# Selective scan: where ScalarE evicts the output projection, and in which groups the squares, the root and the softplus tail are issued

## The chip, the cores and the metric

The program runs on one core of one Trainium2 chip. The metric is the device time in microseconds (us) of that core, from one execution of the whole four-layer program. The kernel before took 2534.01 us, the median of 3 runs (2528.68 to 2546.3).

## The reference, cut to what matters

The program applies four layers to 32 sequences of 256 tokens with 128 features, each as `x = x + layernorm(layer(layernorm(x)))`. Only the third layer, a selective scan (a Mamba-like state space layer), is touched:

```
xv    = silu(causal_conv4(x @ W_in) + conv_b)               # 256 inner channels
dt, B, C = split(xv @ W_x, [8, 16, 16])
delta = softplus(dt @ W_dt + b_dt)
h[t]  = exp(delta[t] * A) * h[t-1] + delta[t] * B[t] * xv[t]   # 256 channels x 16 states
y     = sum over states of h * C  +  xv * D
out   = y @ W_out            # then x + layernorm(out)
```

Softplus is computed stably from `pre = dt @ W_dt + b_dt`: `delta = relu(pre) + ln(1 + e) + (e - ((1 + e) - 1))` with `e = exp(-|pre|)`, where the last term is what the rounding of `1 + e` lost. The layernorm that ends the layer needs only a sum of squares, since W_out is centred beforehand: `rstd = exp(-0.5 * ln(ssq / 128 + eps))`.

## The kernel before, in words

`scan_layer` handles the sequences in 16 pairs (512 columns each). It is a software pipeline over steps k = 0 to 19: in step k the features of pair k are made (flag `a`: transposes, convolution, silu, dt, `pre`), the softplus and B and C of pair k-1 are finished (flag `b`), the states of pair k-2 are scanned (flag `states`), the result of pair k-3 is projected (flag `o`), and the rest of pair k-4 is normalised, added and stored (flag `fin`). Steps 5 to 14 are a register loop of two steps per turn; the others are written out. Every engine runs its own list in program order, and semaphores order the engines against each other.

The states of one pair are 256 channels by 16 states, in 16 **groups** n = 0 to 15 of 128 partitions by 2 x 512 columns. One group is:

- TensorE `u_row(n)` (L1538) spreads delta*xv over the states into one of two PSUM double banks `BD`, and `d_row(n)` (L1552) spreads delta into `DL`.
- ScalarE `decays(n)` (L1666, two instructions) makes exp(delta*A) from `DL`.
- VectorE `drive(n)` (L1761) multiplies `BD` by B in place, and `scan(n)` (L1770) runs the recurrence into `h`.
- GpSimd `product(n)` (L1788) multiplies `h` by C into `hc`.
- TensorE `y_quad(i)` (L1567) sums the states of two groups into PSUM bank `Y`.

`u_row(n + 2)` waits until scan n has ended, as it overwrites the `BD` bank that this scan reads. In TensorE's list each turn n issues `u_row(n + 2)`, `d_row(n + 3)`, on odd n a `y_quad`, and then a piece of other work. All that other work goes through one PSUM bank, `G`: transposes of the next input at n = 0 (L1598), B and C projections at n = 1 and 2 (L1582), convolution at n = 3 to 8, dt at n = 10, `pre` at n = 12 and 13 (L1636), and the output projection at n = 14 (L1648). So each piece waits for the engine that empties `G`. The transposes at n = 0 wait for ScalarE's copy of the output projection out of `G`, and the B projection at n = 1 for ScalarE's copy of the transposes:

```
elif / if n == 0 and a:  pe.wait_ge(s["w_ob"], k - 3)      # L1596, before the transposes
elif n == 1 and b:       pe.wait_ge(s["a_xt"], k + 1)      # L1603, before the B projection
```

ScalarE's list around the end of a step is, before the change: turn 14: `decays(17)`, Exp (L1731), 1 + e (L1733); turn 15: `decays(18)`, Ln (L1736), (1 + e) - 1 (L1738, `one_up`, raises `a_back`), Relu (L1739, raises `a_relu`), the copy of the projection into `w_ob` (L1743), four squares with accumulated sums (L1746); then, in the next step, turn 0: `decays(3)`, the copy of the transposes into `xpad` (L1679); turn 1: `decays(4)`, `b_rep` (L1683), the small Ln and Exp of the root (L1687, L1689); turn 2: `decays(5)`, `c_rep` (L1695); turn 3: `decays(6)`, four scalings into `w_on` (L1700). Two table loads stand at turn 8 (L1710, L1713) and none elsewhere in the loop.

GpSimd's list has, besides 16 products per step: at n = 1 the lost part (L1795), n = 2 its sum with the logarithm (L1798), n = 4 `delta` (L1803), n = 6 `u_in` (L1807), n = 8 the residual sum into `w_y3` (L1812). TensorE reads the new `delta` from turn 13 and the new `u_in` from turn 14. SyncE loads the next inputs, moves `xv` to `xvs`, stores `w_y3` and loads `w_y2`; its waits name `a_t`, `a_silu`, `n_skip` and `w_y3`.

Of the kernel before, what the change touches and what calls it, by code (L numbers as in the profile page):

```python
# [22 lines left out]
ACT = mybir.ActivationFunctionType  # L23
# [8 lines left out]
TS = STEP // P  # L32
# [1394 lines left out]
def scan_layer(nc, d, c, psum):  # L1427
# [13 lines left out]
    with ExitStack() as ctx:  # L1441
# [14 lines left out]
        pre = sb("f_pre", [P, DHV, STEP])  # L1456
        mag = sb("f_mag", [P, DHV, STEP])
        one_up = sb("f_one_up", [P, DHV, STEP])
# [17 lines left out]
        ob = sb("w_ob", [P, TS, D])  # L1476
        on = sb("w_on", [P, TS, D])
        y3 = sb("w_y3", [P, TS, D])
        square = sb("w_square", [P, TS, D])
        ssq = sb("w_ssq", [P, TS])  # L1480
# [4 lines left out]
        DL, Y, G = [psum[:, n * 512:(n + 1) * 512] for n in (4, 5)], psum[:, 6 * 512:7 * 512], psum[:, 7 * 512:8 * 512]  # L1485
# [8 lines left out]
        def since(eng, sem, count):  # L1494

            if not isinstance(count, int) or count > 0:
                eng.wait_ge(sem, count)
# [155 lines left out]
        def act_step(act, k, half, p, a, b, states, o, fin):  # L1653
            q, u = 1 - p, k - 2
            first = u * NS

            def decays(n):

                if not (states if n < NS else b):
                    return  # L1660
                since(act, s["n_h"], first + n - 3)
                hf, r, st = group(n)
                for i in range(2):
                    g = 4 * (st + i) + r
                    act.wait_ge(s["n_d"], 2 * first + (2 * n + i + 1))
                    act.activation(decay[n % 4][:, i, :, 1:], seq(DL[i])[:, :, 1:], ACT.Exp,  # L1666
                                   scale=c["neg_a_r"][:, hf, g:g + 1]).then_inc(s["n_da"], 1)

            def states_out(hf, pair_no, par):

                act.wait_ge(s["n_y"], 8 * pair_no + 4 * hf + 4)
                since(act, s["w_proj"], pair_no - 1)
                act.activation(yt[par][:, hf, :], Y, ACT.Copy).then_inc(s["n_yt"], 1)

            for n in range(NS):
                decays(n + 3)
                if n == 0 and a:
                    act.wait_ge(s["a_t"], k + 1)
                    act.activation(xpad[:, :, TAPS - 1:], seq(G), ACT.Copy).then_inc(s["a_xt"], 1)  # L1679
                if n == 1 and b:  # L1680
                    act.wait_ge(s["b_br"], k)
                    since(act, s["n_dbx"], NS * k - 2 * NS)
                    act.activation(b_rep[q][:, :], G, ACT.Copy).then_inc(s["b_b"], 1)  # L1683
                if n == 1 and fin:

                    act.wait_ge(s["w_sq"], k - 3)
                    act.activation(ln_w[:, :], ssq[:, :], ACT.Ln, bias=EPS, scale=1.0 / D).then_inc(s["w_ln"], 1)  # L1687
                    act.wait_ge(s["w_ln"], k - 3)
                    act.activation(rs_w[:, :], ln_w[:, :], ACT.Exp, scale=-0.5).then_inc(s["w_rs"], 1)  # L1689
                if n == 4 and o:  # L1690
                    states_out(1, k - 3, q)
                if n == 2 and b:
                    act.wait_ge(s["b_cr"], k)
                    since(act, s["n_hc"], NS * k - 2 * NS)
                    act.activation(c_rep[q][:, :], G, ACT.Copy).then_inc(s["b_c"], 1)  # L1695
                if n == 3 and fin:
                    act.wait_ge(s["w_rs"], k - 3)
                    since(act, s["w_y3"], k - 4)
                    for j in range(TS):
                        last = act.activation(on[:, j, :], ob[:, j, :], ACT.Identity, scale=rs_w[:, j:j + 1])  # L1700
                    last.then_inc(s["w_on"], 1)
                if n == 5 and a:
                    act.wait_ge(s["a_conv"], 2 * k + 1)
                    act.activation(xc[:, :], G, ACT.Copy).then_inc(s["a_xc"], 1)  # L1704
                if n == 8 and a:

                    act.wait_ge(s["a_xc"], k + 1)
                    since(act, v_in[p], 16 * half)
                    since(act, s["b_u"], k - 1)
                    act.activation(xv[p][:, 0, :], xc[:, :], ACT.Silu, bias=c["conv_b"][:, 0:1])  # L1710
                    act.wait_ge(s["a_conv"], 2 * k + 2)
                    act.activation(xv[p][:, 1, :], G, ACT.Silu, bias=c["conv_b"][:, 1:2]).then_inc(s["a_silu"], 1)
                    act.preload_act_table_set(EXP_LN)  # L1713
                if n == 11 and a:
                    act.wait_ge(s["a_ssm"], k + 1)
                    act.activation(dtr[:, :], G[0:DR, :], ACT.Copy).then_inc(s["a_dtr"], 1)
                if n == 12 and states:
                    states_out(0, u, p)
                if n in (12, 13) and a:

                    hf = n - 12
                    act.wait_ge(s["a_dt"], 2 * k + (hf + 1))
                    if hf == 0:
                        since(act, s["b_delta"], k)
                    act.activation(pre[:, hf, :], G, ACT.Identity, bias=c["b_dt"][:, hf:hf + 1]).then_inc(s["a_pre"], 1)
                if n == 13 and a:
                    act.wait_ge(s["a_pre"], 2 * k + 2)
                    act.activation(mag[:, :, :], pre[:, :, :], ACT.Abs).then_inc(s["a_abs"], 1)
                if n == 14 and a:
                    act.wait_ge(s["a_abs"], k + 1)  # L1730
                    act.activation(mag[:, :, :], mag[:, :, :], ACT.Exp, scale=-1.0).then_inc(s["a_exp"], 1)  # L1731
                    act.wait_ge(s["a_exp"], k + 1)
                    act.activation(one_up[:, :, :], mag[:, :, :], ACT.Identity, bias=1.0).then_inc(s["a_u1"], 1)  # L1733
                if n == 15 and a:
                    act.wait_ge(s["a_u1"], k + 1)
                    act.activation(log[:, :, :], one_up[:, :, :], ACT.Ln).then_inc(s["a_log"], 1)  # L1736
                    act.wait_ge(s["a_log"], k + 1)
                    act.activation(one_up[:, :, :], one_up[:, :, :], ACT.Identity, bias=-1.0).then_inc(s["a_back"], 1)  # L1738
                    act.activation(pre[:, :, :], pre[:, :, :], ACT.Relu).then_inc(s["a_relu"], 1)  # L1739
                if n == 15 and o:  # L1740
                    act.wait_ge(s["w_proj"], k - 2)
                    since(act, s["w_on"], k - 3)
                    act.activation(ob.rearrange("p j d -> p (j d)"), G, ACT.Copy).then_inc(s["w_ob"], 1)  # L1743
                    act.wait_ge(s["w_ob"], k - 2)
                    for j in range(TS):
                        last = act.activation(square[:, j, :], ob[:, j, :], ACT.Square, accum_out=ssq[:, j:j + 1])  # L1746
                    last.then_inc(s["w_sq"], 1)


        def dve_step(dve, k, half, p, a, b, states, o, fin):  # L1750
# [27 lines left out]
        def pool_step(pool, k, half, p, a, b, states, o, fin):  # L1778
# [11 lines left out]

            for n in range(NS):
                product(n)
                if n == 1 and b:
                    pool.wait_ge(s["a_back"], k)
                    pool.tensor_tensor(mag[:, :, :], mag[:, :, :], one_up[:, :, :], ALU.subtract).then_inc(s["a_lost"], 1)  # L1795
                elif n == 2 and b:
                    pool.wait_ge(s["a_lost"], k)
                    pool.tensor_tensor(log[:, :, :], log[:, :, :], mag[:, :, :], ALU.add).then_inc(s["a_soft"], 1)  # L1798
                elif n == 4 and b:
                    pool.wait_ge(s["a_soft"], k)  # L1800
                    pool.wait_ge(s["a_relu"], k)
                    since(pool, s["n_d"], 2 * NS * (k - 2))
                    pool.tensor_tensor(delta[q][:, :, :], pre[:, :, :], log[:, :, :], ALU.add).then_inc(s["b_delta"], 1)  # L1803
                elif n == 6 and b:
                    pool.wait_ge(s["b_delta"], k)
                    since(pool, s["n_u"], NS * (k - 2))
                    pool.tensor_tensor(u_in[q][:, :, :], delta[q][:, :, :], xv[q][:, :, :], ALU.mult).then_inc(s["b_u"], 1)  # L1807
                elif n == 8 and fin:
                    pool.wait_ge(s["w_on"], k - 3)
                    pool.wait_ge(s["w_y2_loaded"], 16 * k - 48)  # L1810
                    since(pool, s["w_stored"], 16 * k - 64)
                    pool.tensor_tensor(y3[:, :, :], on[:, :, :], y2r[:, :, :], ALU.add).then_inc(s["w_y3"], 1)  # L1812
# [674 lines left out]
```

## Time and profile before

| | us |
|---|---|
| median of 3 runs | 2534.01 |
| profiled execution, device time | 2526.28 |
| its span, first to last instruction | 2524.5 |
| first scan starts, last scan ends | 1304.5, 2284.6 |
| mean granted TensorE clock over the span | 0.88 of full speed |

The span is the time from the first to the last instruction of the profiled execution; 1.8 us lie around it. The scan layer's recurrence fills the stretch from 1304.5 to 2284.6 us, 980.1 us. Times in the trace count from the span's start. In the views below a row gives the engine, the line of the kernel, the operation and the tiles; idle time before an instruction stands in brackets with the engine, tile and line that ended it.

### The profile page before, as it was taken

The numbers are of one execution on the slowest core, as the hardware profiler recorded it, in microseconds if no ns is written. First come the engines' busy times: TensorE is split into PE (matmuls) and PEld (weight loads), VectorE is DVE, ScalarE is ACT, GpSimd is POOL, SyncE is SP. The second block draws the span as 40 slices with busy tenths as digits, with TensorE's granted clock in tenths as the row PEclk, the third lists the DMA queues.
The fourth block names the chain that finished last, engine by engine and source line by source line (L and its number), as shares of the span: only waits on it lengthen the run. The fifth ranks groups of instructions, "written<-read, shape, count | busy, mean of one in ns | idle before, by whom it ended". The sixth has DMA issues, their size and how long they took to land. (4 is left out here: it accounts for less than half of the span.)

```text
span 2524.5 us, 40082 instructions
## 1 busy us (share of the span) xinstructions
PE 1984.2 (79%) x12634; PEld 995.4 (39%) x12661; DVE 1729.6 (69%) x3563; ACT 1500.9 (59%) x2916; POOL 1104.6 (44%) x702
## 2 busy tenths in 40 slices
PE   2687887887787775399379898888888888865997
PEld 0354554454444443399332222222222222212443
DVE  4556666565656523277339888888888888895786
ACT  1576666676666642277255566556655665544876
POOL 1121122222112200278448777777777777762000
PEclk8899999999999976699679888889988998877999
DMA  3010000010000000122100000000000000003432
GB/s 141 9 30 22 23 23 26 23 39 23 22 22 23 26 14 9 50 74 80 63 25 17 9 22 21 21 21 21 21 21 21 21 21 17 18 16 85 96 94 73
DMA packets 98865, 88.51 MB, mean 35 GB/s; under 512 B 8417, under 2 KB 85393, under 8 KB 98337
## 3 DMA queue, kind: packets, MB, share of 16 engines
q1 hardware_dynamic: 91936, 68.52, 9.5%
q0 software_dynamic: 6784, 18.10, 2.1%
q8 instruction: 87, 1.43, 0.2%
q14 instruction: 58, 0.47, 0.1%
HBM read 38.01 MB, written 27.61 MB: 26 GB/s over the span
## 5 line engine op out<-in xcount | busy, mean ns | idle before, releaser
L1788 POOL TENSOR_TENSOR hc<-h,c_rep 128x1024 f32<-128x1024 f32 x256 | 603.4, 2358 | 243.4 <-DVE h L1770 233.7
L1770 DVE TENSOR_TENSOR_SCAN h<-decay,bank 128x1024 f32<-128x1024 f32 x256 | 585.4, 2287 | 30.4 <-DVE bank L1761 9.5
L1666 ACT ACTIVATE decay<-bank,neg_a_r 128x510 f32<-128x510 f32 x512 | 322.6, 680 | 278.8 <-PE bank L1552 277.6
L1538 PE MATMUL bank<-u_in,sel_rows 32*128 32x512 f32 x1024 | 331.6, 699 | 98.7 <-DVE h L1770 98.7
L1761 DVE TENSOR_TENSOR bank<-bank,b_rep 128x1024 f32<-128x1024 f32 x256 | 309.8, 1210 | 125.3 <-PE bank L1538 74.0
L1552 PE MATMUL bank<-delta,sel_rows 32*128 32x512 f32 x1024 | 360.8, 710 | 1.1 <-ACT decay L1666 1.1
L662 ACT ACTIVATE es<-bank 128x384 f32<-128x384 f32 x512 | 210.0, 501 | 124.5 <-PE bank L467 124.5
L1011 POOL DMA_INDIRECT rows_in_dram<-row,idx x64 | 66.5, 1039 | 428.9 <-DVE row L954 414.3
L1538 PEld LDWEIGHTS bank<-u_in,sel_rows 32*128 32x128 f32 x1024 | 89.5, 198 | 299.1 <-DVE h L1770 218.7
L442 PE MATMUL bank<-xt,w_a 128*128 128x512 f32 x224 | 140.8, 722 | 67.5 <-DVE rot_b L820 32.5
L1567 PE MATMUL bank<-hc,y_sel 128*32 128x512 f32 x1024 | 158.5, 697 | 0.0
L1574 PE MATMUL bank<-xpad,w_conv 128*128 128x512 f32 x256 | 132.1, 632 | 2.9 <-ACT xc L1704 1.4
L481 PE MATMUL bank<-es,v_a 128*32 128x256 f32 x1024 | 89.6, 422 | 39.9 <-DVE o_tok L812 38.6
L1552 PEld LDWEIGHTS bank<-delta,sel_rows 32*128 32x128 f32 x1024 | 110.6, 201 | 24.9 <-ACT decay L1666 22.9
L2378 POOL DMA_DIRECT2D out_dram<-r_res x16 | 12.2, 760 | 210.1 <-DVE r_res L2249 210.1
L501 PE MATMUL bank<-h_t,w_a 128*128 128x512 f32 x128 | 85.4, 754 | 17.1 <-ACT g L685 13.8
L459 PE MATMUL bank<-q_t,k_m 32*128 32x256 f32 x1024 | 92.1, 429 | 0.0
L1582 PE MATMUL bank<-xv,w_bc 128*128 128x512 f32 x128 | 85.1, 801 | 6.8 <-ACT xpad L1679 6.1
L493 PE MATMUL bank<-consts,avs 128*128 128x128 f32 x256 | 41.9, 286 | 57.3 <-ACT avs L668 57.3
L991 POOL TENSOR_TENSOR x1b<-x,rows 128x512 f32<-128x512 f32 x16 | 20.2, 1264 | 146.3 <-DVE pneg L851 146.3
L442 PEld LDWEIGHTS bank<-xt,w_a 128*128 128x128 f32 x224 | 42.3, 219 | 105.8 <-DVE rot_b L820 36.2
L1004 POOL TENSOR_TENSOR mag<-mag,one_up 128x512 f32<-128x512 f32 x16 | 20.6, 1286 | 139.6 <-ACT one_up L725 139.6
(334 smaller groups left out, 4205.5 us busy)
## 6 DMA issues: line engine op xcount, KB each, us to landing
r_tw<-r_o_t SPq DMA_DIRECT2D x96, 128.0 KB, 2.3
xvs<-xv SPq DMA_DIRECT2D x16, 512.0 KB, 2.9
xs<-rows_in_dram SPq DMA_DIRECT2D x72, 68.0 KB
w<-in_w_dram SPq DMA_DIRECT2D x2, 2048.0 KB
x_in<-in_x_dram SPq DMA_DIRECT2D x16, 256.0 KB
xlb_dram<-xl SPq DMA_DIRECT2D x16, 256.0 KB
xlb_m<-xlb_dram SPq DMA_DIRECT2D x16, 256.0 KB
x_m<-in_x_dram SPq DMA_DIRECT2D x16, 256.0 KB
```

The lines of the kernel that those rows point to most:

```text
L442: pe.matmul(bank[:, :], weight, xt[p][:, :], start=True, stop=True).then_inc(sem, 1)
L459: pe.matmul(RING[st][:, 0:T], kk[:, 0:P], qq, start=True, stop=True, tile_position=(32 * st, 0))
L481: pe.matmul(dst[:, col:col + T], v_a[par][:, 2 * b, HS * st + v, :], e[:, 0:T], start=True, stop=True, tile_position=(0, 32 * st))
L662: last = act.activation(es[(n % 2) * HS + st][:, :], RING[st][:, 0:3 * P], ACT.Exp, scale=DH ** -0.5)
L1538: last = pe.matmul(BD[n % 2][:, i * STEP:(i + 1) * STEP], sel[at:at + 32, r, :], u_in[p if n < NS else q][at:at + 32, hf, :], start=True, ...
L1552: pe.matmul(DL[i], sel[at:at + 32, r, :], delta[p if n < NS else q][at:at + 32, hf, :], start=True, stop=True, tile_position=(at, 0)).then ...
L1567: last = pe.matmul(Y[32 * st:32 * st + 32, :], c["y_sel"][:, r, :], hc[(2 * i + st // 2) % RING][:, st % 2, :], start=False, stop=r == 3, ...
L1574: last = pe.matmul(seq(G), c["w_conv"][:, tap, hf * P:(hf + 1) * P], xpad[:, :, tap:tap + T], start=tap == 0, stop=tap == TAPS - 1)
L1666: act.activation(decay[n % 4][:, i, :, 1:], seq(DL[i])[:, :, 1:], ACT.Exp, scale=c["neg_a_r"][:, hf, g:g + 1]).then_inc(s["n_da"], 1)
L1761: dve.tensor_tensor(pair_of(BD[n % 2]), pair_of(BD[n % 2]), b_rep[p if n < NS else q][:, :].unsqueeze(1).to_broadcast([P, 2, STEP]), ALU.m ...
L1770: dve.tensor_tensor_scan(flat(h[n % RING]), decay[n % 4].rearrange("p i b t -> p (i b t)"), BD[n % 2], 0.0, ALU.mult, ALU.add).then_inc(s[ ...
L1788: pool.tensor_tensor(hc[n % RING][:, :, :], h[n % RING][:, :, :], c_rep[p][:, :].unsqueeze(1).to_broadcast([P, 2, STEP]), ALU.mult).then_i ...
```

## The change

Only orders of issue and the waits that go with them change; every instruction stays, with its operands.

- ScalarE copies the projection out of `G` (`w_ob`) right after `decays(18)` in turn 15, ahead of the big Ln.
- The subtraction `one_up` - 1 and the Relu move from the end of turn 15 to turn 0 of the next step, after `decays(3)` and ahead of the `xpad` copy.
- The four squares move from the end of turn 15 to turn 1 of the next step, after `b_rep`; the root's small Ln and Exp move from turn 1 to turn 2, ahead of `c_rep`.
- GpSimd's five ops each move one group later: n = 1, 2, 4, 6, 8 become 2, 3, 5, 7, 9.

```diff
             for n in range(NS):
                 decays(n + 3)
+                if n == 0 and b:
+                    act.wait_ge(s["a_log"], k)
+                    act.activation(one_up[:, :, :], one_up[:, :, :], ACT.Identity, bias=-1.0).then_inc(s["a_back"], 1)
+                    act.activation(pre[:, :, :], pre[:, :, :], ACT.Relu).then_inc(s["a_relu"], 1)
                 if n == 0 and a:
...
                 if n == 1 and fin:
+                    act.wait_ge(s["w_ob"], k - 3)
+                    for j in range(TS):
+                        last = act.activation(square[:, j, :], ob[:, j, :], ACT.Square, accum_out=ssq[:, j:j + 1])
+                    last.then_inc(s["w_sq"], 1)
+                if n == 2 and fin:
                     act.wait_ge(s["w_sq"], k - 3)
                     act.activation(ln_w[:, :], ssq[:, :], ACT.Ln, bias=EPS, scale=1.0 / D).then_inc(s["w_ln"], 1)
...
+                if n == 15 and o:
+                    act.wait_ge(s["w_proj"], k - 2)
+                    since(act, s["w_on"], k - 3)
+                    act.activation(ob.rearrange("p j d -> p (j d)"), G, ACT.Copy).then_inc(s["w_ob"], 1)
...
                 if n == 15 and a:
                     act.wait_ge(s["a_u1"], k + 1)
                     act.activation(log[:, :, :], one_up[:, :, :], ACT.Ln).then_inc(s["a_log"], 1)
-                    act.wait_ge(s["a_log"], k + 1)
-                    act.activation(one_up[:, :, :], one_up[:, :, :], ACT.Identity, bias=-1.0).then_inc(s["a_back"], 1)
-                    act.activation(pre[:, :, :], pre[:, :, :], ACT.Relu).then_inc(s["a_relu"], 1)
-                if n == 15 and o:
-                    act.wait_ge(s["w_proj"], k - 2)
-                    since(act, s["w_on"], k - 3)
-                    act.activation(ob.rearrange("p j d -> p (j d)"), G, ACT.Copy).then_inc(s["w_ob"], 1)
-                    act.wait_ge(s["w_ob"], k - 2)
-                    for j in range(TS):
-                        last = act.activation(square[:, j, :], ob[:, j, :], ACT.Square, accum_out=ssq[:, j:j + 1])
-                    last.then_inc(s["w_sq"], 1)
...
                 product(n)
-                if n == 1 and b:
+                if n == 2 and b:          # lost part; the ops at 2, 4, 6, 8 move to 3, 5, 7, 9 likewise
```

## Rows read from the trace of the kernel before

**Rows 1.** Groups of instructions, scan layer's stretch: count, busy us, mean ns, idle before.

```profile
L1788 POOL TENSOR_TENSOR hc<-h,c_rep 128x1024 f32<-128x1024 f32 x256 | 603.4, 2358 | 243.4 <-DVE h L1770 233.7 <-issue 6.2 <-PE bank L1567 1.1
L1770 DVE TENSOR_TENSOR_SCAN h<-decay,bank 128x1024 f32<-128x1024 f32 x256 | 585.4, 2287 | 30.4 <-DVE bank L1761 9.5 <-ACT decay L1666 1.9 <-issue 1.3
...
L1761 DVE TENSOR_TENSOR bank<-bank,b_rep 128x1024 f32<-128x1024 f32 x256 | 309.8, 1210 | 125.3 <-PE bank L1538 74.0 <-remote 51.3
```

**Rows 2.** Waits of VectorE from 1400 to 2290 us: total, times, longest.

```profile
DVE bank L1761 <- PE bank L1538: 72.0, 26, 4.8
```

**Rows 3.** VectorE in order of time, drives that waited: start, us, idle in brackets.

```profile
1430.86 1.23 DVE L1761 TENSOR_TENSOR bank<-bank,b_rep 128x1024 f32<-128x1024 f32 x1 [1.31 <-PE bank L1538]
...
1438.78 1.23 DVE L1761 TENSOR_TENSOR bank<-bank,b_rep 128x1024 f32<-128x1024 f32 x1 [4.32 <-PE bank L1538]
...
2186.51 1.23 DVE L1761 TENSOR_TENSOR bank<-bank,b_rep 128x1024 f32<-128x1024 f32 x1 [4.01 <-PE bank L1538]
```

**Rows 4.** All engines in order of time across one step boundary, 1485 to 1501 us.

```profile
1484.83 1.25 ACT L1666 ACTIVATE decay<-bank,neg_a_r 128x510 f32<-128x510 f32 x2
1485.96 1.05 ACT L1736 ACTIVATE f_log<-f_one_up 128x1024 f32<-128x1024 f32 x1
...
1487.37 2.29 DVE L1770 TENSOR_TENSOR_SCAN h<-decay,bank 128x1024 f32<-128x1024 f32 x1 [0.19 <-DVE bank L1761]
...
1488.96 0.58 ACT L1743 ACTIVATE w_ob<-bank 128x512 f32<-128x512 f32 x1
...
1489.59 1.12 PE L1598 MATMUL bank<-consts,g_xn 128*128 128x128 f32 x4 [2.14 <-ACT w_ob L1743]
...
1490.63 1.22 PE L1538 MATMUL bank<-u_in,sel_rows 32*128 32x512 f32 x2
...
1490.75 1.24 ACT L1666 ACTIVATE decay<-bank,neg_a_r 128x510 f32<-128x510 f32 x2
...
1491.89 0.58 ACT L1679 ACTIVATE xpad<-bank 128x512 f32<-128x512 f32 x1
1492.04 2.07 PE L1552 MATMUL bank<-delta,sel_rows 32*128 32x512 f32 x3
...
1494.57 2.29 DVE L1770 TENSOR_TENSOR_SCAN h<-decay,bank 128x1024 f32<-128x1024 f32 x1 [0.19 <-DVE bank L1761]
...
1495.91 3.47 PE L1582 MATMUL bank<-xv,w_bc 128*128 128x512 f32 x4
...
1500.48 1.23 DVE L1761 TENSOR_TENSOR bank<-bank,b_rep 128x1024 f32<-128x1024 f32 x1 [3.62 <-PE bank L1538]
```

**Rows 5.** Stretches: length, busy us of PE, PEld, DVE, ACT, POOL, granted TensorE clock, DMA.

```profile
1485.30:1488.70 3.40, 1.34 (x8) 0.51 (x8) 3.21 (x3) 3.37 (x5) 2.36 (x1) 1.00 0.00 0
1488.70:1498.90 10.20, 9.31 (x24) 3.59 (x24) 7.78 (x5) 5.00 (x15) 9.16 (x4) 0.50 0.00 0
...
1365.80:1376.00 10.20, 9.48 (x42) 3.25 (x39) 9.56 (x6) 7.23 (x11) 9.12 (x5) 1.00 0.09 26
```

**Rows 6.** Who waited for the projection's copy, from TensorE's waits, 1400 to 2290 us.

```profile
PE bank L1598 <- ACT w_ob L1743: 28.6, 12, 2.4
```

**Rows 7.** All engines in order of time, boundary of steps 2 and 3, 1365 to 1376 us.

```profile
1367.33 0.66 PE L1598 MATMUL bank<-consts,g_xn 128*128 128x128 f32 x4
...
1372.46 1.98 PE L1582 MATMUL bank<-xv,w_bc 128*128 128x512 f32 x4
...
1375.55 1.23 DVE L1761 TENSOR_TENSOR bank<-bank,b_rep 128x1024 f32<-128x1024 f32 x1 [0.38 <-PE bank L1538]
```

**Rows 8.** Groups of ScalarE and GpSimd that move, scan layer's stretch; columns as in rows 1.

```profile
L1803 POOL TENSOR_TENSOR delta<-f_pre,f_log 128x1024 f32<-128x1024 f32 x16 | 37.7, 2359 | 0.1
...
L1746 ACT ACTIVATE w_square<-w_ob 128x128 f32<-128x128 f32 x64 | 19.0, 298 | 0.5
...
L1738 ACT ACTIVATE f_one_up<-f_one_up 128x1024 f32<-128x1024 f32 x16 | 16.9, 1056 | 0.5
...
L1739 ACT ACTIVATE f_pre<-f_pre 128x1024 f32<-128x1024 f32 x16 | 16.6, 1040 | 0.0
```

More of the change, by code:

```diff
@@ L1792, in pool_step @@
                 product(n)
-                if n == 1 and b:
+                if n == 2 and b:
                     pool.wait_ge(s["a_back"], k)
                     pool.tensor_tensor(mag[:, :, :], mag[:, :, :], one_up[:, :, :], ALU.subtract).then_inc(s["a_lost"], 1)
-                elif n == 2 and b:
+                elif n == 3 and b:
                     pool.wait_ge(s["a_lost"], k)
                     pool.tensor_tensor(log[:, :, :], log[:, :, :], mag[:, :, :], ALU.add).then_inc(s["a_soft"], 1)
-                elif n == 4 and b:
+                elif n == 5 and b:
                     pool.wait_ge(s["a_soft"], k)
@@ L1803, in pool_step @@
                     pool.tensor_tensor(delta[q][:, :, :], pre[:, :, :], log[:, :, :], ALU.add).then_inc(s["b_delta"], 1)
-                elif n == 6 and b:
+                elif n == 7 and b:
                     pool.wait_ge(s["b_delta"], k)
@@ L1807, in pool_step @@
                     pool.tensor_tensor(u_in[q][:, :, :], delta[q][:, :, :], xv[q][:, :, :], ALU.mult).then_inc(s["b_u"], 1)
-                elif n == 8 and fin:
+                elif n == 9 and fin:
                     pool.wait_ge(s["w_on"], k - 3)
```

## The prediction

> **What bounds the kernel now.** I read the groups of instructions first. In the scan layer VectorE does 256 scans of 2.287 us and 256 drives of 1.210 us, 895 us together; GpSimd's products come to 603 us [rows 1]. The layer's scans run from 1304.5 to 2284.6 us, 980 us, so VectorE sets the pace and some 85 us are its idle time. What ends that idle time stands in VectorE's waits: 72.0 us in 26 waits are drives waiting for TensorE's `u_row` [rows 2]. A microsecond off these waits is a microsecond off the time, as long as nothing else becomes late.
>
> In order of time the 26 fall into two kinds. 13 are long, 3.62 to 4.75 us, the first at 1438.78 and the last at 2186.51, one per step boundary, summing to 55.1 us. The other 13 are 1.08 to 1.52 us and sum to 16.9; four of them (4.9 us, the first at 1430.86) are the drive just ahead of a long one [rows 3], the other nine lie at the end of a step and have another cause.
>
> One boundary in order of time shows the cause [rows 4]. `decays(18)` ends at 1486.08. ScalarE then does the big Ln, the subtraction and the Relu, and only at 1488.96 the copy `w_ob`. TensorE, whose list is in order, waits 2.14 us for it before the transposes, at 1489.59. Behind the transposes stand `u_row(3)`, `d_row(4)`, the `y_quad`, the B projection and then `u_row(4)`, which drive 4 needs. Scan 3 ends at 1496.86; drive 4 starts at 1500.48. In the stretches [rows 5] the granted clock is 1.00 (2.4 GHz) up to 1488.70, with TensorE busy 1.34 of 3.40 us, and 0.50 (1.2 GHz) for the next 10.2 us. So the wait costs twice: the start is late, and the work after it runs at the lower level. The B projection takes 3.47 us there against 1.98 at the higher one [rows 4, 7]. This wait for `w_ob` is seen 12 times, 28.6 us in TensorE's waits [rows 6].
>
> The trace holds a boundary without it: between steps 2 and 3 nothing has been projected yet. There the transposes follow TensorE's other work at once, the clock stays at 1.00 over 10.2 us [rows 5], and the drive waits 0.38 us [rows 7]. It lacks the projection at turn 14 too, so it is near to the changed kernel, not equal.
>
> **The change part by part.** First the copy moved up, worked on the boundary of rows 4. After `decays(18)` at 1486.08 comes the copy, 0.58 us, done at 1486.66. TensorE has `u_row(2)` and `d_row(3)` until about 1487.4 (scan 0 ends near 1486.2, the start of scan 1 less a drive of 1.21; plus 1.2 for the two, as below). So the transposes no longer wait; they start some 2.2 us earlier.
>
> Next, `u_row(3)`. It waits for scan 1, which ends at 1487.37 + 2.29 = 1489.66; it started at 1490.63, 0.97 late. `d_row(4)` must also have `decays(3)`, which stood behind the squares and ended at 1491.99 [rows 4]. Now `decays(3)` comes after the Ln: 1486.66 + 1.05 + 1.24 = 1488.95. So both can start at 1489.66.
>
> The subtraction and the Relu (1.056 and 1.040 us [rows 8]) now stand ahead of the `xpad` copy: 1488.95 + 2.10 + 0.58 = 1491.63. At the higher level TensorE reaches the B projection, which needs `xpad`, at 1489.66 + 1.2 + 1.0 = 1491.9 (half of the 2.4 and 1.8 us that the two pieces take at the lower level [rows 4]). So `xpad` is just in time, with 0.3 us to spare. Where ScalarE is later, this is the next wait; I charge 2 us in all for it (13 times 0.15; bounds 0 and 13 us, a wait of 1 us each time).
>
> At the higher level the projection ends at 1493.9 and `u_row(4)` at 1495.1, against 1496.86 when drive 4 needs it: 1.8 us early, no wait. At the lower level the same chain starts 2.0 us earlier than before (1489.66 + 2.4 + 1.8 = 1493.9 against 1495.91), and the wait is 3.62 - 2.0 = 1.6 us.
>
> Which level will hold is the one unknown. The boundary without the wait says the higher; against it, TensorE still pauses from the transposes' end, about 1488.3, to 1489.66. I take the higher level for two thirds of the 13 boundaries, as that boundary is the nearest row, and the lower for one third: 13/3 x 1.6 = 7 us, rounded up to 8. Bounds: 0 us, and 13 x 1.6 = 21 us.
>
> The squares (four of 0.298 us, with their sums read out about 1.3 us) move between `b_rep` and `decays(5)`, and the small Ln and Exp before `c_rep`. They delay `decays(5)` by 1.3 us; scan 5 is four groups of 3.5 us behind `u_row(3)`, so at the 1489.66 of rows 4 `decays(5)` has until about 1501. Cost 0; without that cover 1.3 us per step. TensorE's `d_row(6)` is queued behind `decays(5)` too, two groups later: covered likewise.
>
> GpSimd's five ops, 2.36 us each but the half-sized last, go one group later, 3.5 us. The new `delta` comes after product 5 and is read at turn 13, `u_in` after product 7 for turn 14. Cost 0; uncovered, 3.5 us per step. Its queue stays at 16 products and these ops, 47 us and the last one per step [rows 1, 8], under the 56 us of VectorE. SyncE's store of `w_y3` and the next `w_y2` load slip by the same group and are needed a step later; the next input's load, behind `a_t`, goes earlier. No transfer is added. The moved ops stay clear of turn 8 and its two table loads. The nine small waits at the ends of steps stay: 12.0 us, with bounds of 8 us either way, as other boundaries may lengthen or shorten them.
>
> **The sum.** 55.1 + 4.9 - 8 - 2 = 50 us off. The profiled execution took 2526.28 us (span 2524.5 and 1.8 around it), which gives 2476; it lies 7.7 under the median of the runs, 2534.01, so in that measure I expect 2484. Ends of this case: all 60 and 8 of the small waits gone, 2466; 21 and 5 us left, 2500.
>
> **Rivals.** *The clock still falls at every boundary.* The change gives TensorE no work, it only moves its pause by 2 us: for this speak the low busy time ahead of the fall [rows 5] and the pause that is left; against it, the boundary without the wait. The drive then waits 1.6 us 13 times: 26 us gained, 2508; with the four smaller waits gone too 2503; if only the late start of 0.97 us is won, 13 us, 2521. The Trainium skill, "TensorE: Matmul & The Clock Gate" (Part 1, What's actually happening), speaks for this rival: "the default state is throttled, and activity releases the throttle", so that an earlier start without more work would not keep the clock up. The fall after a stretch of little work agrees with it [rows 5].
>
> *The wait is only handed on.* TensorE is let go early but stands at the B projection for `xpad`, which now has 2.10 us more ahead of it. If ScalarE is 2.5 us later than worked out above, TensorE starts the projection at 1494.1 at the lower level, as late as in the first rival, and with more delay nothing is won: 2534, within 1%. For it: only 0.3 us to spare. Against it: `xpad` ended at 1492.47 before [rows 4] and comes earlier in this working.
>
> *ScalarE becomes the bound (slower).* In turns 0 and 1 its list grows by 2.10 + 1.3 = 3.4 us, in the copies' path to B and C (`xpad`, `b_rep`, `c_rep`), one behind the other with TensorE's projections. If this came on top of today's waits it costs 13 x 3.4 = 44 us: 2578; half of it 2556. It decides from the point where `xpad` ends later than 1491.9 + 1.8 + 3.62 = 1497.3 in rows 4, 5.7 us after my figure. Against it: what moves there leaves turn 15, just ahead on the same engine.
>
> That the change does not do what it says I give no chance: TensorE waits for the copy by its semaphore, and the copy is issued earlier.
>
> **Chances and range.** Forecast 0.61, clock falls everywhere 0.25, handed on 0.08, slower 0.06. About 1%, 25 us, is what a measurement of this kernel can tell from no change; that line is 2509. Faster: the forecast and half of the first rival, 0.74. Same: the other half and the handed-on wait, 0.20. Slower: 0.06. The range runs from 2466 to 2515; it leaves out the last two cases, the first rival's slow end (0.04) and a little below.
>
> **What would show it.** Right: TensorE's wait for `w_ob` ahead of the transposes is gone or below 5 us in all; VectorE's drives wait under 30 us for `u_row` instead of 72; the clock stays at 1.00 across most boundaries; the layer's scans take about 930 us instead of 980. First rival: 0.50 after every boundary, drives still waiting near 1.6 us. Handed on: TensorE's B projection waits for `xpad`. Slower: scans waiting for `decays` or products for GpSimd. It would be wrong if the nine small waits multiply, since a shorter step changes where in it the clock falls.

## The result, and the profile after

The changed kernel took 2466.71 us, the median of 10 runs (2460.7 to 2488.35), against 2532.44 us for the kernel before, also of 10. The ratio is 0.9756, 95% interval 0.9726 to 0.9786: 2.4% faster. The profiled execution took 2468.28 us, 58.0 less than the one before. The sum had 2476 for it, and 2484 for the median.

VectorE's waits, from 1290 to 2240 us of the changed kernel (line numbers have moved by two: L1763 is the drive, L1772 the scan). Columns: total, times, longest.

```profile
DVE bank L1763 <- PE bank L1538: 13.6, 12, 1.4
```

Over the whole layer 74.0 us [rows 1] have become 13.6 us in 12 waits (72.0 us in 26 waits was the count from 1400 us on [rows 2]). All 13 long waits are gone, and with them the short ones on the drive just ahead of a long one. The prediction counted four of these, 4.9 us. The view of the kernel before in order of time has seven, 8.3 us together: those at 1430.86 [rows 3], 1680.83, 1867.55 and 2116.78, and these three:

```profile
1554.89 1.23 DVE L1761 TENSOR_TENSOR bank<-bank,b_rep 128x1024 f32<-128x1024 f32 x1 [1.14 <-PE bank L1538]
...
1618.39 1.23 DVE L1761 TENSOR_TENSOR bank<-bank,b_rep 128x1024 f32<-128x1024 f32 x1 [1.08 <-PE bank L1538]
...
1929.98 1.23 DVE L1761 TENSOR_TENSOR bank<-bank,b_rep 128x1024 f32<-128x1024 f32 x1 [1.15 <-PE bank L1538]
```

So only six of the small waits, 8.7 us, had another cause. In the changed kernel this kind has grown: eleven of the 12 waits that are left are the drive of group 0, whose `u_row` TensorE issues at the end of the step before. No other wait of VectorE in the layer has grown by more than 1.8 us, the groups of instructions show nearly the same durations, and VectorE's idle time before the drives is now mostly the one wait of 52.0 us ahead of the first drive; the kernel before had one of 51.3 us [rows 1].

```profile
L1790 POOL TENSOR_TENSOR hc<-h,c_rep 128x1024 f32<-128x1024 f32 x256 | 602.1, 2361 | 182.2 <-DVE h L1772 175.9 <-issue 6.1
L1772 DVE TENSOR_TENSOR_SCAN h<-decay,bank 128x1024 f32<-128x1024 f32 x256 | 585.3, 2286 | 30.3 <-DVE bank L1763 11.3 <-issue 1.3 <-ACT decay L1666 0.2
...
L1763 DVE TENSOR_TENSOR bank<-bank,b_rep 128x1024 f32<-128x1024 f32 x256 | 309.2, 1208 | 65.6 <-remote 52.0 <-PE bank L1538 13.6
```

One boundary of the changed kernel, all engines in order of time, answers to [rows 4]. L1741 is the copy, L1749 the big Ln, L1679 and L1680 the subtraction and the Relu, L1683 the `xpad` copy.

```profile
1536.34 1.25 ACT L1666 ACTIVATE decay<-bank,neg_a_r 128x510 f32<-128x510 f32 x2
...
1537.48 0.59 ACT L1741 ACTIVATE w_ob<-bank 128x512 f32<-128x512 f32 x1
1537.96 1.06 ACT L1749 ACTIVATE f_log<-f_one_up 128x1024 f32<-128x1024 f32 x1
1538.69 0.66 PE L1598 MATMUL bank<-consts,g_xn 128*128 128x128 f32 x4
1538.90 1.27 ACT L1666 ACTIVATE decay<-bank,neg_a_r 128x510 f32<-128x510 f32 x2
...
1540.04 1.08 ACT L1679 ACTIVATE f_one_up<-f_one_up 128x1024 f32<-128x1024 f32 x1
...
1540.23 1.12 PE L1552 MATMUL bank<-delta,sel_rows 32*128 32x512 f32 x3
...
1541.94 0.62 ACT L1683 ACTIVATE xpad<-bank 128x512 f32<-128x512 f32 x1
...
1542.61 1.98 PE L1582 MATMUL bank<-xv,w_bc 128*128 128x512 f32 x4 [0.26 <-ACT xpad L1683]
...
1546.71 1.21 DVE L1763 TENSOR_TENSOR bank<-bank,b_rep 128x1024 f32<-128x1024 f32 x1
```

The transposes do not wait any more, `decays(3)` runs beside them instead of after them, the B projection takes 1.98 us where it took 3.47, and drive 4 (the last row) starts without idle time. The B projection does wait 0.26 us for `xpad`, where the working had 0.3 us to spare. The granted clock of two stretches around this boundary, and of the scan layer as a whole; columns as in [rows 5]:

```profile
1535.50:1538.90 3.40, 3.40 (x19) 1.25 (x19) 3.21 (x3) 3.40 (x5) 2.36 (x1) 1.00 0.00 0
1538.90:1549.10 10.20, 9.64 (x48) 3.32 (x50) 9.63 (x7) 8.87 (x23) 8.12 (x4) 1.00 0.00 0
1306.10:2223.40 917.30, 800.89 (x3839) 260.03 (x3837) 873.37 (x511) 567.39 (x994) 752.12 (x329) 0.92 0.06 20
```

At this boundary the clock stays at 1.00 (2.4 GHz) where the kernel before had 10.2 us at 0.50. The layer's scans take 917.3 us instead of 980.1. Of these 62.8 us the program keeps 58.0: the first scan starts 1.6 us later, and the work behind the last scan takes 3.2 us longer (243.1 against 239.9).

### The profile page after: what moved, and what is told of

Same layout as the page of the kernel before. It is cut to its first block and busy times, and to the rows that moved or that the text cites. A ratio compares the mean times of both kernels' runs of the same rounds, so it can differ in the third digit from the quotient of the medians.

```text
span 2466.5 us, 40082 instructions
## 1 busy us (share of the span) xinstructions
PE 1938.5 (79%) x12634; PEld 982.8 (40%) x12661; DVE 1727.1 (70%) x3563; ACT 1494.1 (61%) x2916; POOL 1103.4 (45%) x702
## 3 DMA queue, kind: packets, MB, share of 16 engines
q8 instruction: 87, 1.43, 0.2%
## 5 line engine op out<-in xcount | busy, mean ns | idle before, releaser
L1772 DVE TENSOR_TENSOR_SCAN h<-decay,bank 128x1024 f32<-128x1024 f32 x256 | 585.3, 2286 | 30.3 <-DVE bank L1763 11.3
L1538 PE MATMUL bank<-u_in,sel_rows 32*128 32x512 f32 x1024 | 324.2, 686 | 111.8 <-DVE h L1772 110.3
L1763 DVE TENSOR_TENSOR bank<-bank,b_rep 128x1024 f32<-128x1024 f32 x256 | 309.2, 1208 | 65.6 <-remote 52.0
L1552 PE MATMUL bank<-delta,sel_rows 32*128 32x512 f32 x1024 | 348.7, 686 | 1.4 <-ACT decay L1666 1.4
L1567 PE MATMUL bank<-hc,y_sel 128*32 128x512 f32 x1024 | 153.1, 675 | 0.0
L685 ACT ACTIVATE g<-bank,vec 128x512 f32<-128x512 f32 x64 | 44.0, 688 | 60.0 <-PE bank L501 59.3
```

The lines of the kernel that those rows point to most:

```text
L1538: last = pe.matmul(BD[n % 2][:, i * STEP:(i + 1) * STEP], sel[at:at + 32, r, :], u_in[p if n < NS else q][at:at + 32, hf, :], start=True, ...
L1552: pe.matmul(DL[i], sel[at:at + 32, r, :], delta[p if n < NS else q][at:at + 32, hf, :], start=True, stop=True, tile_position=(at, 0)).then ...
L1567: last = pe.matmul(Y[32 * st:32 * st + 32, :], c["y_sel"][:, r, :], hc[(2 * i + st // 2) % RING][:, st % 2, :], start=False, stop=r == 3, ...
L1763: dve.tensor_tensor(pair_of(BD[n % 2]), pair_of(BD[n % 2]), b_rep[p if n < NS else q][:, :].unsqueeze(1).to_broadcast([P, 2, STEP]), ALU.m ...
L1772: dve.tensor_tensor_scan(flat(h[n % RING]), decay[n % 4].rearrange("p i b t -> p (i b t)"), BD[n % 2], 0.0, ALU.mult, ALU.add).then_inc(s[ ...
```

## The experiments

The trace agrees with the forecast, but the change has four parts, and the prediction gave the gain to the first, the copy. The runs below take the parts one by one. Theory A: the copy's place is what counts. Theory B: the copy and the spread (subtraction, Relu and squares moved out of turn 15) are both needed. The subtraction and the Relu are called the tail below. Theory C, formed after the first runs: what counts is how early `decays(3)` starts on ScalarE.

**The copy alone.** On the kernel before:

```diff
+                if n == 15 and o:                 # the copy, now ahead of the big Ln
+                    ...
                 if n == 15 and a:
                     ... ACT.Ln ...; ACT.Identity, bias=-1.0 ...; ACT.Relu ...
                 if n == 15 and o:
-                    ...  ob copy ...
                     ...  four squares ...
```

> The kernel before with one edit: the copy w_ob comes ahead of the big Ln; subtraction, Relu and squares stay behind it in turn 15, GpSimd unchanged. Theory A (the copy's place is all that matters, TensorE's pause and its clock follow from it): as the changed kernel, 2467 (within 8 us), VectorE's drives wait under 20 us for u_row. Theory B (the copy and the spread are both needed): the transposes start early, but decays(3) still stands behind Ln, subtraction, Relu and squares and ends near its old place, so d_row(4) and the xpad copy, and with them the B projection, are hardly earlier: drives wait 0.5 us per boundary if the clock stays at 1.00, about 3 us if it falls to 0.50. Between the two I expect some 20 to 45 us off, 2487 to 2512.

Measured: 2521.2 us, ratio 0.9971 (0.9955 to 0.9987). Theory A falls, and even the 20 us of the in-between case were not reached. TensorE's waits, columns as in [rows 6]:

```profile
PE bank L1552 <- ACT decay L1666: 26.4, 15, 2.2
```

and one boundary of this kernel in order of time:

```profile
1733.31 1.24 ACT L1666 ACTIVATE decay<-bank,neg_a_r 128x510 f32<-128x510 f32 x2
1734.03 2.51 PE L1552 MATMUL bank<-delta,sel_rows 32*128 32x512 f32 x4 [2.07 <-ACT decay L1666]
...
1738.33 3.59 PE L1582 MATMUL bank<-xv,w_bc 128*128 128x512 f32 x4
...
1743.03 1.23 DVE L1762 TENSOR_TENSOR bank<-bank,b_rep 128x1024 f32<-128x1024 f32 x1 [5.05 <-PE bank L1538]
```

The 28.6 us that TensorE waited for `w_ob` [rows 6] have become 26.4 us for `decays(3)`, which still stands behind Ln, subtraction, Relu and squares. The pause has only moved two instructions on in TensorE's list. The clock falls after it as before (the B projection takes 3.59 us), and the drive waits 5.05 us. In the kernel before this second wait was hidden behind the first. Theory B has the order right, but its 3 us for a drive at the lower clock were too few: at most boundaries it is 4.6 to 5.3 us.

**The squares alone.** On the kernel before, the four squares go to turn 1 and the root's Ln and Exp to turn 2; the copy stays behind Ln, subtraction and Relu.

```diff
                 if n == 1 and fin:
+                    ...  four squares ...
+                if n == 2 and fin:
                     ...  small Ln, Exp ...
```

> The kernel before with one edit: the four squares move to turn 1 and the small Ln and Exp to turn 2; the copy w_ob stays behind Ln, subtraction and Relu, GpSimd unchanged. TensorE's wait for w_ob ahead of the transposes stays at about 28 us in all. Theory A: nothing gained beyond 5 us, 2527 to 2534, since the pause and the fall of the clock stay. Theory B: decays(3) ends 1.3 us earlier, so d_row(4) is not late any more: about 1 us per boundary, 13 us off, 2519; the clock falls as before.

Measured: 2502.87 us, ratio 0.9896 (0.9873 to 0.9919): 26 us off, twice what theory B had, though the wait for `w_ob` stayed. TensorE's and VectorE's waits:

```profile
PE bank L1598 <- ACT w_ob L1748: 28.8, 12, 2.4
```

```profile
DVE bank L1762 <- PE bank L1538: 49.4, 37, 3.5
```

With `decays(3)` 1.3 us earlier, `d_row(4)` runs together with `u_row(3)` right behind the transposes, although the clock still falls (0.53 and 0.50 in two stretches of 3 us of the boundary at 1730 us). So taking 1.3 us of ScalarE's work from in front of `decays(3)` gave 26 us, and taking away all of the waiting for the copy, in the run before, gave 7.

**The tail put back.** On the changed kernel, subtraction and Relu return behind the big Ln in turn 15.

```diff
                 if n == 0 and b:
-                    ... ACT.Identity, bias=-1.0 ...; ACT.Relu ...
                 if n == 15 and a:
                     ... ACT.Ln ...
+                    ... ACT.Identity, bias=-1.0 ...; ACT.Relu ...
```

> The changed kernel with one part undone: subtraction and Relu return to the end of turn 15, behind the big Ln (the copy stays ahead of it, the squares stay in turn 1, GpSimd one group later). decays(3) is then 2.1 us later, the xpad copy is where the changed kernel has it. If the B projection's xpad is what d_row(4) and u_row(4) hang on, the same time as the changed kernel, within 6 us of 2467. If TensorE's own order (d_row(4) behind decays(3)) counts, drives wait up to 1 us more at each of 13 boundaries: 2480.

Measured: 2499.42 us, ratio 0.9881 (0.9854 to 0.9909). 33 us are lost again, more than either case named. Two of the views, TensorE's waits and VectorE in order of time:

```profile
PE bank L1552 <- ACT decay L1666: 11.7, 14, 1.0
```

```profile
1620.63 1.23 DVE L1762 TENSOR_TENSOR bank<-bank,b_rep 128x1024 f32<-128x1024 f32 x1 [2.24 <-PE bank L1538]
```

TensorE waits only 0.9 us per boundary for `decays(3)`, but the clock falls afterwards at all twelve boundaries of this kind (the B projection takes 3.46 us at this one), and the drive waits 2.24 us here and up to 4.17 us elsewhere. My case for this run priced the pause and forgot the clock behind it.

**GpSimd put back.** On the changed kernel, groups 2, 3, 5, 7, 9 become 1, 2, 4, 6, 8 again.

> The changed kernel with GpSimd's five ops back in their old groups 1, 2, 4, 6 and 8. Both theories: no difference from the changed kernel, within 4 us of 2467, since delta and u_in are read many groups later either way. If GpSimd stands waiting for the subtraction, which now comes a turn later, its products and the y_quads behind them would be late: a wait of GpSimd for f_one_up of over 5 us in the loop, and a time above 2475.

Measured: 2466.48 us, ratio 0.9764 (0.9736 to 0.9792). GpSimd's ops are worth nothing in either place.

**TensorE kept at work while it waits.** On the kernel before:

```diff
                     else:
+                        for _ in range(2):
+                            pe.matmul(Y, zero[:, :], c["w_c"][:, 0:STEP], start=False, stop=False, skip_group_check=True)
                         pe.wait_ge(s["w_ob"], k - 3)
```

> The kernel before with TensorE kept at work while it waits: two more matmuls of 128x128 weights that are all zero, 128x512 moving, accumulated onto bank Y (so they add nothing) just ahead of the wait for w_ob in turn 0. The transposes start as late as before. Theory of the clock (most of the long waits is paid at the lower clock level that follows the pause): the clock stays at 1.00 across the boundaries, the long waits of drive 4 fall from 3.6 to 4.8 us to under 1.5 us, 35 to 55 us off, 2477 to 2497, although w_ob comes as late as ever. Theory of the late start (the pause itself is paid): the long waits stay above 3 us and the time above 2520. If the clock falls all the same, as in the kernel before.

The tile `zero` holds zeros, so the two matmuls add nothing to `Y`.

Measured: 2502.37 us, ratio 0.9891 (0.9874 to 0.9907). One boundary, TensorE's rows in order of time and the drive behind them (L1598 are the added matmuls, L1601 the transposes, L1583 the B projection), then the clock over it:

```profile
1666.10 1.98 PE L1598 MATMUL bank<-w_c,zero_w 128*128 128x512 f32 x4
...
1668.52 0.66 PE L1601 MATMUL bank<-consts,g_xn 128*128 128x128 f32 x4 [0.43 <-ACT w_ob L1746]
...
1670.40 1.69 PE L1553 MATMUL bank<-delta,sel_rows 32*128 32x512 f32 x4 [0.17 <-ACT decay L1669]
...
1673.02 1.98 PE L1583 MATMUL bank<-xv,w_bc 128*128 128x512 f32 x4
...
1676.11 1.23 DVE L1764 TENSOR_TENSOR bank<-bank,b_rep 128x1024 f32<-128x1024 f32 x1 [1.90 <-PE bank L1539]
```

```profile
1668.00:1671.00 3.00, 2.40 (x12) 1.04 (x11) 2.81 (x3) 2.97 (x12) 3.00 (x2) 1.00 0.00 0
1671.00:1674.00 3.00, 3.00 (x15) 0.93 (x14) 2.81 (x2) 1.67 (x3) 3.00 (x2) 1.00 0.00 0
```

The transposes start as late as ever, but the clock stays at 1.00 and the drive waits 1.90 us instead of the mean 4.24 (55.1 over 13). So it is at eight of the twelve boundaries that have the added work (1.82 to 2.17 us). At the other four the clock falls all the same, and the drive waits 5.14 to 5.46 us. Neither theory has it alone: where the clock holds, about 2.3 us of a long wait were paid at the lower level, and 1.9 us are the late start itself. The total came out 5 us above the range of the clock's theory; those four, some 3.3 us longer than the eight, are more than enough for that.

**Subtraction and Relu alone, and the copy put back.** Two runs for theory C. The first is the kernel before with only the tail in turn 0; the copy then follows the big Ln by itself. The second is the changed kernel with the copy behind the big Ln.

```diff
                 if n == 0 and b:                  # tail_alone, on the kernel before
+                    ... ACT.Identity, bias=-1.0 ...; ACT.Relu ...
                 if n == 15 and a:
                     ... ACT.Ln ...
-                    ... ACT.Identity, bias=-1.0 ...; ACT.Relu ...
```

> The kernel before with one edit: subtraction and Relu move to turn 0 behind decays(3). By itself this puts the copy right behind the big Ln; the squares stay behind the copy, ahead of decays(3); GpSimd as before. Theory C: decays(3) ends 1.3 us later than in the changed kernel and 1.7 us earlier than before, the xpad copy about 1.3 us later than in the changed kernel, so the B projection waits about 1 us for xpad; drives wait 0 to 1 us per boundary: 2470 to 2485, most of the gain. Theory A: the copy is 1.05 us later than in the changed kernel and 2.1 us earlier than before: about two thirds of the gain, 2488. Theory D (each of the three moves is worth a third): 2510.

> The changed kernel with the copy w_ob moved back behind the big Ln (subtraction and Relu stay in turn 0, squares in turn 1). Theory C (what counts is how early decays(3) starts on ScalarE, since d_row(4) waits for it; the copy only has to come before scan 1 ends): copy and Ln change places, decays(3) starts at the same time, the transposes start 0.4 us later and still end before scan 1 does: no difference from the changed kernel, within 5 us of 2467. Theory A (the copy's early place is what counts): part of the waits returns, above 2480.

Measured: the tail alone 2475.38 us, ratio 0.9783 (0.9761 to 0.9804); the copy put back 2467.36 us, ratio 0.9758 (0.9733 to 0.9783). The tail alone brings nine tenths of the gain, and putting the copy back loses nothing, although TensorE does wait for it again. First the copy put back, TensorE's and VectorE's waits, then VectorE's of the tail alone:

```profile
PE bank L1598 <- ACT w_ob L1749: 4.1, 11, 0.4
```

```profile
DVE bank L1763 <- PE bank L1538: 9.3, 8, 1.8
```

```profile
DVE bank L1762 <- PE bank L1538: 24.8, 16, 3.1
```

Both times lie where theory C had them; theory A had 2488 for the first and over 2480 for the second. The waits of the tail alone are not as expected, though: not up to 1 us at each boundary, but in steps 6 to 15 the drive waits 0.2 us or not at all at six boundaries, and 2.8 to 3.2 us at the four others, where the clock falls to 0.50. What decides between these two kinds was not tested. Moving the tail takes 2.1 us off the front of the copy and of `decays(3)` at once; moving the copy alone takes 3.15 us off the first and nothing off the second.

The runs fall in line by what stands on ScalarE between `decays(18)` and `decays(3)`, worked out from the durations in the rows (Ln, subtraction and Relu about 1.05 us each, copy 0.58, squares 1.3):

| about | kernels | faster than the kernel before by |
|---|---|---|
| 5.0 us | before; copy alone | 0; 0.3% |
| 3.7 us | squares alone; tail put back | 1.0%; 1.2% |
| 2.9 us | tail alone | 2.2% |
| 1.6 us | copy put back; changed kernel | 2.4%; 2.4% |

The `xpad` copy, which moves along with `decays(3)`, gives no such order: it stands equally early with the squares alone, with the tail put back and in the changed kernel. No run moves `decays(3)` by itself.

**Extra work where the clock still falls.** In the register loop of the changed kernel one fall is left in every step, after turn 12. The stretch before one of them and the fall itself:

```profile
1520.40:1523.80 3.40, 1.98 (x10) 0.89 (x10) 3.31 (x3) 2.07 (x4) 2.35 (x1) 1.00 0.00 0
1523.80:1530.60 6.80, 6.62 (x22) 1.93 (x26) 6.62 (x5) 1.52 (x3) 4.70 (x2) 0.50 0.19 75
```

On the changed kernel:

```diff
                         pe.wait_ge(s["a_dtr"], k + 1)
+                        if states:
+                            pe.matmul(G, c["w_conv"][:, 0, 0:P], c["w_c"][:, 0:STEP], start=True, stop=True)
```

> The changed kernel with one more matmul per step, 128x128 weights, 128x512 moving, into bank G in turn 12 ahead of the dt matmul that overwrites it. In the changed kernel the clock falls to 0.50 once per step, after turn 12, and drives wait 13.6 us in 12 waits for u_row there. Theory of the clock: with the extra work the clock stays at 1.00 in most steps there, the waits go, and in spite of the added work 8 to 13 us come off: 2454 to 2459 against the changed kernel's 2467. If these waits come from TensorE's load and not from its clock, the extra matmul adds to them: 2470 to 2480. If the clock falls a turn earlier or later instead: as the changed kernel, within 4 us.

Measured: 2452.6 us, ratio to the kernel before 0.9696 (0.9675 to 0.9717), some 0.6% below the changed kernel's 0.9756. The added group on TensorE, and VectorE's waits, from 1290 to 2230 us:

```profile
L1637 PE MATMUL bank<-w_c,w_conv 128*128 128x512 f32 x28 | 15.8, 645 | 0.0
```

```profile
DVE bank L1765 <- PE bank L1538: 0.4, 1, 0.4
```

15.8 us of work whose result is thrown away take 13.2 us of VectorE's waits (13.6 to 0.4) and some 14 us off the time. With that VectorE hardly waits for TensorE in the scan layer, and this version beats both kernels. The clock still falls in this kernel, for shorter times: after the transposes at five of the twelve boundaries where TensorE pauses there for 1.5 to 1.7 us, and just ahead of the added matmul in five steps. No drive waits behind any of these. The Trainium skill, "TensorE: Matmul & The Clock Gate" (Part 1, What's actually happening), says that activity releases the throttle; this run and the eight boundaries of the one with TensorE kept at work agree, and at its other four boundaries the same added work was not enough.

## Why the prediction was right, and where it was not

*What bounds it, and where the gain lies.* Right: the long waits and those just ahead of them are gone, and the profiled execution is 58.0 us shorter. The 60 us are in part luck: with seven waits ahead instead of four it was 63.4 us that went, and the waits at the ends of steps took some of it back.

*The copy moved up.* The times came out as worked: the transposes no longer wait. But the part "What bounds the kernel now" put the double cost on the wait for `w_ob`, and this is the reading that failed. The copy alone gave 0.3%, and without its early place the full gain remained. The trace names the wait that ends last, and behind it stood a second one of nearly the same length, for `decays(3)`. The step on `u_row(3)` did work out `decays(3)` and put it in the sum, which is why the sum holds; but it gave it no price apart from the copy's, and the runs show that this part is the one that counts.

*The clock.* I had a third of the boundaries at 0.50, 8 us. Measured: drive 4 waits at no boundary, so the term is 0. This is the term that was mis-sized, and in two ways. First, the working had TensorE pause from 1488.3 to 1489.66, 1.4 us; in the changed kernel it pauses 0.30 us behind the transposes at nine boundaries of the register loop, as here:

```profile
1539.65 0.70 PE L1538 MATMUL bank<-u_in,sel_rows 32*128 32x512 f32 x2 [0.30 <-DVE h L1772]
```

TensorE runs later against VectorE than was worked out (drive 0, just ahead, waits for it), so its work is packed closer: 3.40 of 3.40 us busy ahead of the transposes, against 1.34 of 3.40 [rows 5]. That this is what keeps the clock up was not tested by itself. Second, a fall at the boundary need not cost 1.6 us: at the loop's first boundary the pause is 1.68 us (up to 1481.44), the clock falls (the B projection takes 2.76 us), and drive 4 still does not wait. The rival with the clock falling at every boundary did not happen here; it is what copy and squares without the tail give: the run with the tail put back lies at 2499.42, near that rival's 2503 to 2508.

*The new wait for `xpad`.* TensorE waits for it 12 times, 3.1 us in all; I had 2 us, but on VectorE's account, where it is 0: the time to spare behind it covers it (1.8 us in the working, 1.1 at the boundary above, where `u_row(4)` ends at 1545.64).

*The nine small waits.* 12.0 us forecast to stay; 13.6 in 12 waits are left in all, 9.3 to 13.6 in the three profiles of kernels at this time. The size is within its bounds, but by luck: there were six such waits, 8.7 us, as three of the nine belonged to a long wait, and the six grew to eleven as every step of the loop now has one.

*GpSimd, the squares' new place, SyncE: cost 0.* Right for GpSimd by the run that puts it back. Right for the squares too: of the scans' idle time 0.2 us in all ended with a `decays`.

*The sum and the two measures.* Against the profiled execution the sum missed by 8 us (2476 against 2468.28). VectorE's waits for `u_row` fell by 60.4 us (74.0 to 13.6) where the sum had 50: the 8 of the clock and the 2 of `xpad` did not come, and the miscounted small waits nearly cancel. Of that the 58.0 us of the whole program are left, as said above. Against the median it missed by 17 (2484 against 2466.71), because the profiled execution before was taken to lie 7.7 us under its median (6.2 by all ten runs) and the one after lies 1.6 above; an offset carried from one kernel to the next is not a term.

## What to carry to other kernels

When an in-order engine waits for a late instruction of another in-order engine, look at what it needs next from the same engine: everything behind that late instruction is late as well, and moving the named one ahead only hands the wait to the next. Move the work that is in front of both. And a pause of TensorE is priced with what follows it: here a pause of some two microseconds cost about as much again at the lower clock. Where the engine behind has time to spare, as in the kernel with the extra matmul, a short fall makes no drive wait.

## What the runs showed of the hardware

Matmuls with all-zero weights can hold the clock up: with 1.98 us of them in the pause it stayed at 1.00 at eight of twelve boundaries. One extra matmul per step (recorded as two of 0.645 us) removed a fall to 0.50 that came in every step of the register loop after turn 12, with 1.16 to 1.43 us of waiting behind it. In the stretch before that fall TensorE was busy 1.98 of 3.40 us. With the tail put back, pauses of 0.2 to 0.4 and 0.8 to 1.0 us close together were followed by the lower level at all twelve boundaries; with the extra matmul in turn 12, one pause of 1.5 to 1.7 us was followed by it at only five of twelve. The length of a pause alone does not tell.
